# Neighbour sums of a graph network with source and operand roles exchanged, five source tiles to a group

## What was changed

The roles in the sums are exchanged: a 128 x 128 tile of counts is the weight, and 512 columns stream past it, the high and low parts of one source tile's features side by side. A destination tile has one PSUM bank, with nodes on the partitions. The ring has 11 slots of one source tile (128 x 640). TensorE takes five source tiles as a group and, within it, all five products of one destination tile before those of the next.

In the sage layers and the last one, the left transform now goes before the sums: the next layer's left and right products are taken together when a tile is finished, by three products of split high and low parts (a full-precision product before). In the first layer the left transform stays behind the sums. The loops over blocks are written out.

```diff
-        ring = sb("ring", [P, B, TB, NW])
+        ring = sb("ring", [P, SLOTS, BW])           # SLOTS = 11
-        def sums(pe, k, b, seq, w, i, dt):
-            ...
-            for a in range(TB):
-                for h in range(KD):
-                    q = 2 * w + h
-                    ...
-                    for x, part in enumerate(X):
-                        mm = pe.matmul(banks[q][:, 0:NW],
-                                       part[:, TB * i + a, h * P:(h + 1) * P].bitcast(dt),
-                                       ring[:, slot, a].bitcast(dt),
-                                       start=first and x == 0, stop=last and x == 1)
+        def slot_free(sp, m):
+            k, b, a = m // (T * B), m // T % B, m % T
+            if a < T - 1:
+                sp.wait_ge(S["pc"], (k * B + b) * (T - 1) + a + 1)
+            else:
+                sp.wait_ge(S["g"], k * T + (b + 1) * TB)
+        def add_tile(pe, k, b, i, a, dt):
+            m, n = (k * B + b) * T + a, k * T + b * TB + i
+            if i == 0:
+                pe.wait_ge(s_A[m % SLOTS], 16 * (m // SLOTS + 1))
+                if k > 0 and b == 0:
+                    pe.wait_ge(S["cp"], (k - 1) * T + a + 1)
+                    pe.wait_ge(S["vt"], (k - 1) * T + a + 1)
+            if a == 0:
+                wait(pe, S["ev"], n - TB + 1)
+            mm = pe.matmul(psum[i].rearrange("p (w c) -> p w c", w=2),
+                           ring[:, m % SLOTS, i * P:(i + 1) * P].bitcast(dt),
+                           parts[sides(k)[0]][:, :, a].bitcast(dt), start=(a == 0), stop=(a == T - 1))
+            if a == T - 1:
+                mm.then_inc(S["g"], 1)
+            elif i == TB - 1:
+                mm.then_inc(S["pc"], 1)
+        def unit(pe, k, b, u, dt):
+            i, a0 = u % TB, u // TB * TB
+            for a in range(a0, a0 + TB):
+                add_tile(pe, k, b, i, a, dt)
...
+            STEADY = {
+                "gcn": at(pr=[8, 12, 16, 19, 22], tr=[6, 10, 14, 17, 20], ta=[0, 4, 8, 12, 15], lin=[1, 5, 9, 13, 16]),
+                "sage": at(tr=[1, 5, 9, 13, 17], pr=[3, 7, 11, 15, 19]),
+                "last": at(tr=[5, 9, 13, 16, 19], pr=[7, 11, 15, 18, 21]),
+            }
...
                     def tile_step(k, b, what, i):
...
+                            for h in range(KD):
+                                xh, xl = xT_h[:, z, h].bitcast(F32R), xT_l[:, z, h].bitcast(F32R)
+                                wh, wl = w_h[:, h, cols].bitcast(F32R), w_lo[:, h, cols].bitcast(F32R)
+                                pe.matmul(to, xh, wh, start=(h == 0), stop=False)
+                                pe.matmul(to, xh, wl, start=False, stop=False)
+                                mm = pe.matmul(to, xl, wh, start=False, stop=(h == KD - 1))
+                    def block_of(k, b, dt):
+                        older, plan = ((k, b - 1), STEADY[KINDS[k]]) if b > 0 else ((k - 1, B - 1), OVER[KINDS[k - 1]])
+                        for u in range(UNITS):
+                            unit(pe, k, b, u, dt)
+                            for what, i in plan.get(u, []):
+                                tile_step(*older, what, i)
...
+                    def summed(k, b, i):                 # VectorE, straight from PSUM
+                        ch.link(v.scalar_tensor_tensor(tmp, U[:, 0:D], inv_dst[:, t:t + 1], R[:, t],
+                                                       ALU.mult, ALU.add))
+                        v.scalar_tensor_tensor(tile[:, i], U[:, D:2 * D], inv_dst[:, t:t + 1], tmp,
+                                               ALU.mult, ALU.add).then_inc(S["ev"], 1)
```

More of the change, by code:

```diff
@@ L48 @@
 NW = BW // 2
-HB = 2 * B
+SLOTS = 11
 EXACT = 2048
@@ L940, in build @@
         own = sb("own", [P, T, D])
-        w_l = sb("w_l", [P, KD, 2 * D])
-        w_r = sb("w_r", [P, KD, D])
+        w_raw, w_h, w_lo = (sb(n, [P, KD, 2 * D]) for n in ("w_raw", "w_h", "w_lo"))
         bias_l = sb("bias_l", [P, 2, D])
@@ L945, in build @@
         ident_r = sb("ident_r", [P, P])
-        ring = sb("ring", [P, B, TB, NW])
-        s_A = [sem(f"a_A{i}") for i in range(B)]
-        S = {n: sem("a_" + n) for n in "wt pc g ev lin tr xt rm r h cp sq vc v2 vt".split()}
+        ring = sb("ring", [P, SLOTS, BW])
+        s_A = [sem(f"a_A{i}") for i in range(SLOTS)]
+        S = {n: sem("a_" + n) for n in "w0 wl wt pc g ev gt gh lin u tr xh xl rm h ow cp sq vc v2 vt r".split()}
         wview = lambda W: W.rearrange("(k p) n -> p k n", p=P)
@@ L955, in build @@
         KINDS = ["gcn", "sage", "sage", "last"]
-        banks = psum[0:4]
-        high, low = [parts[0][:, 0]], [parts[0][:, 1]]
+        UNITS, EARLY = T, T - TB
         sides = lambda k: (k % 2, 1 - k % 2)
[L961 to L974, removed]
-                for h in range(KD):
[L976 to L980, removed]
@@ L1057, in _ @@
                 body(0, True)
-                sp.dma_start(w_l[:], wview(gW)).then_inc(S["wt"], 16)
-                sp.dma_start(w_r[:], wview(Wr[0])).then_inc(S["wt"], 16)
+                sp.dma_start(w_raw[:, :, 0:D], wview(Wl[0])).then_inc(S["w0"], 16)
+                sp.dma_start(w_raw[:, :, D:2 * D], wview(Wr[0])).then_inc(S["w0"], 16)
                 for q, row in enumerate((gb1, gb2)):
-                    sp.dma_start(bias_l[:, q], row.broadcast_to([P, D])).then_inc(s_bias, 16)
+                    sp.dma_start(bias_l[:, q], row.broadcast_to([P, D])).then_inc(S["w0"], 16)
                 with sp.Fori(1, NST // RS) as it:
                     body(it, False)
[L1064 to L1073, removed]
+                for m in range(EARLY + SLOTS):
+                    k = m % T * B + m // T
+                    sp.wait_ge(s_out[k % 2], 16 * (k // 2 + 1))
+                    if m >= SLOTS:
+                        slot_free(sp, m - SLOTS)
+                    load_counts(sp, m)
             @block.vector
@@ L1102, in body @@
                                         ALU.is_equal)
-                        before = words[u // 4] >> 6
+                        before = (words[u // 4] >> 6) & 127
                         if u % 4:
@@ L1144, in ahead @@
                 def ahead(dt):
[L1146 to L1152, removed]
+                    pe.wait_ge(s_turns, BK + 2)
+                    for u in range(EARLY):
+                        if u < TB:
+                            pe.wait_ge(s_high, TB)
+                            pe.wait_ge(s_low, TB)
+                        else:
+                            pe.wait_ge(s_high, u + 1)
+                            pe.wait_ge(s_low, u + 1)
+                        unit(pe, 0, 0, u, dt)
                 pe.wait_ge(s_most, 2)
@@ L1318, in build @@
         rstd = sb("rstd", [P, TB])
-        f_A = [[sem(f"f_A{z}{i}") for i in range(2)] for z in range(2)]
         with ExitStack() as ac:
[L1322 to L1327, removed]
-            rows_v = counts_v.rearrange("b p a c -> p a b c")
[L1330 to L1351, removed]
[4 rows of a table removed]
-            OUT = [[(0, 0), (0, 1)], [(0, 2), (0, 3)], [(0, 4), (0, 5)], [(0, 6), (1, 0), (1, 1)],
-                   [(1, 2), (1, 3), (1, 4)], [(1, 5), (1, 6)]]
-            LEFT = [wview(gW), wview(Wl[0]), wview(Wl[1]), wview(Wl[2])]
-            RIGHT = [wview(Wr[0]), wview(Wr[1]), wview(Wr[2]), wview(W3)]
-            BIAS = [bl[0], bl[1], bl[2], b3]
-            LINKS = {"gcn": 7, "sage": 1, "last": 5}
-            bU, bV = psum[4:6], psum[6:8]
-            width = lambda k: 2 * D if KINDS[k] == "gcn" else D
-            f_tmp = T_buf[:, 0:2 * D].rearrange("p (z c) -> p z c", z=2)
-            f = {n: sem("f_" + n) for n in "tr ev mm vc sq h rd in".split()}
@@ new lines, in build @@
+            tile = T_buf[:, 0:TB * D].rearrange("p (i c) -> p i c", i=TB)
+            xT_h, xT_l = xT[:, 0:2], xT[:, 2:4]
+            bias_r, tmp, aux, aT_row = (T_buf[:, (TB + j) * D:(TB + j + 1) * D] for j in range(4))
+            aT = aT_row.rearrange("p (k n) -> p k n", k=KD)
+            buf = lambda k, n: 0 if k == 0 else n % 2
+            bT, bL, bY = psum[5][:, 0:D], psum[6], psum[7]
+            by_half = lambda X: X.rearrange("p (k n) -> p k n", k=KD)
+            LEFT = [wview(Wl[0]), wview(Wl[1]), wview(Wl[2])]
@@ new lines, in build, with at @@
+            RIGHT = [wview(Wr[0]), wview(Wr[1]), wview(Wr[2])]
+            BIAS = [bl[0], bl[1], bl[2], b3]
+            width = lambda k: 2 * D if k < 3 else D
+            normed_before = lambda k, t: t if k == 0 else T + t
+            Y = lambda k, part, t: parts[sides(k)[1]][:, part, t]
+            def at(**steps):
+                order = {}
+                for what, units in steps.items():
+                    for i, u in enumerate(units):
+                        order.setdefault(u, []).append((what, i))
+                return order
@@ new lines, in build @@
+            V_ORDER = {
+                "gcn": "n0 l0 n1 y0 l1 n2 y1 l2 n3 y2 l3 n4 y3 l4 y4".split(),
```

(244 more changed lines are left out.)

290 lines of the change are left out of this document (83 added, 207 removed), and 4 rows, old and new, of the table LAST.

## The program it belongs to

```python
def gcn_conv(x, edge_index, W, b, n_nodes):            # block 2: relu(conv1) + conv2 of the same x
    h = x @ W
    msg = h[src] * (dinv[src] * dinv[dst])[:, None]    # with self-loops
    return jax.ops.segment_sum(msg, dst, num_segments=n_nodes) + b

def _sage_conv(x, src, dst, Wl, bl, Wr, num_nodes):    # block 3: three of them, relu between
    mean = segment_sum(x[src], dst) / max(deg, 1)
    return mean @ Wl.T + bl + x @ Wr.T

h = x @ W + b                                          # block 4
agg = segment_sum(h[col], row)  /  deg
x = _layernorm(x + block(x))                           # after each block
```

## Baseline

| | |
|---|---|
| time, median of 3 | 3272.42 us |
| the profiled execution's span | 3707.1 us |
| TensorE matmul busy | 3298.7 us (89%), 19277 instructions |
| TensorE weight load busy | 2783.2 us (75%) |
| VectorE busy | 2156.1 us (58%) |
| ScalarE busy | 1576.1 us (43%) |
| DMA, mean over the span | 163 GB/s, 605.46 MB |
| loads of the ring of counts | 250 of 800 KB, 4.3 us from issue to landing |

### One profiled run, no edit

How to read it: one execution, slowest core, us unless ns; L and a number is a source line. 1 busy time by engine, 2 the same in 40 slices (tenths; PEclk the granted TensorE clock), 3 DMA queues, 4 the chain that set the end, 5 groups by cost and what they waited for, 6 DMA issues and landing times. The chain is left out here.

```text
span 3707.1 us, 68629 instructions
## 1 busy us (share of the span) xinstructions
PE 3298.7 (89%) x19277; PEld 2783.2 (75%) x19278; DVE 2156.1 (58%) x5404; ACT 1576.1 (43%) x3210; POOL 1363.5 (37%) x1410
## 2 busy tenths in 40 slices
PE   7688888888888888888888889899999999999999
PEld 6466766777767666767676766777888999999888
DVE  7566666666666665666666668899444211124422
ACT  2344545554555444555454547777111111111244
POOL 2556666666666555666665422222000000000000
PEclk9799999999999999999999989999999999999999
DMA  4444444444444433444444368888755666666465
GB/s 159 138 124 129 129 129 130 136 132 126 134 133 134 124 119 118 129 132 132 135 125 120 97 190 254 253 263 264 228 176 176 205 210 211 205 218 203 144 206 163
DMA packets 288343, 605.46 MB, mean 163 GB/s; under 512 B 38577, under 2 KB 195850, under 8 KB 288266
## 3 DMA queue, kind: packets, MB, share of 16 engines
q1 hardware_dynamic: 170848, 321.14, 28.0%
q0 software_dynamic: 73216, 232.67, 20.7%
q10 hardware_dynamic: 44202, 50.63, 4.0%
HBM read 493.97 MB, written 110.32 MB: 163 GB/s over the span
## 5 line engine op out<-in xcount | busy, mean ns | idle before, releaser
L998 PE MATMUL bank<-ring,parts 128*128 128x320 f32 x4000 | 641.6, 316 | 5.4 <-issue 2.5
L998 PEld LDWEIGHTS bank<-ring,parts 128*128 128x128 f32 x4000 | 595.1, 188 | 16.3 <-issue 10.9
L679 PE MATMUL bank<-w2h,hidden2h 108*128 108x256 f32 x1248 | 421.0, 337 | 143.1 <-DVE rows_out L906 112.0
L624 POOL DMA_INDIRECT msgs<-rows_out,sidx x416 | 427.5, 1028 | 306.9 <-PE bank L712 157.4
L617 POOL DMA_INDIRECT p_in<-p_tab,gidx x416 | 402.1, 967 | 289.2 <-issue 125.6
L617 POOL DMA_INDIRECT q_in<-q_tab,gidx x416 | 408.7, 982 | 231.3 <-issue 116.1
L679 PE MATMUL bank<-hidden1h,w1h 128*108 128x512 f32 x936 | 422.1, 451 | 23.7 <-DVE hidden2l L867 22.0
L679 PEld LDWEIGHTS bank<-w2h,hidden2h 108*128 108x128 f32 x1248 | 248.6, 199 | 194.0 <-DVE rows_out L906 142.4
L680 PE MATMUL bank<-hidden1l,w1h 128*108 128x512 f32 x936 | 382.6, 409 | 0.1
L681 PE MATMUL bank<-hidden1h,w1l 128*108 128x512 f32 x936 | 380.0, 406 | 0.0
L681 PE MATMUL bank<-w2h,hidden2l 108*128 108x256 f32 x1248 | 366.1, 293 | 4.2 <-issue 4.1
(11 more groups left out here) (243 smaller groups left out, 6137.6 us busy)
## 6 DMA issues: line engine op xcount, KB each, us to landing
ring<-counts SPq DMA_DIRECT2D x250, 800.0 KB, 4.3
R_buf<-msgs SPq DMA_DIRECT2D x544, 130.0 KB, 3.0
counts<-cells ACTq DMA_DIRECT2D x125, 320.0 KB, 3.4
eT<-in_edge_T SPq DMA_DIRECT2D x104, 256.0 KB
p_in<-p_tab,gidx POOLq DMA_INDIRECT x416
q_in<-q_tab,gidx POOLq DMA_INDIRECT x416
msgs<-rows_out,sidx POOLq DMA_INDIRECT x416
p_tab<-p_out SPq DMA_DIRECT2D x25, 208.0 KB, 1.9
```

The costliest lines, as they stand in the source:

```text
L624: pool.indirect_dma_start(out=msgs[:], in_=rows_out[:, z, c], in_offset=None, out_offset=bass.IndirectOffsetOnAxis(ap=sidx[:, z, c:c + 1], ...
L679: pe.matmul(out, lh.bitcast(F32R), rh.bitcast(F32R), start=first, stop=False)
L998: mm = pe.matmul(banks[q][:, 0:NW], part[:, TB * i + a, h * P:(h + 1) * P].bitcast(dt), ring[:, slot, a].bitcast(dt), start=first and x == ...
```

## Forecast, written ahead of the run

TensorE was taken to set the pace in the four layers; some 14 us from the sums plus the transforms' changes made 15 to 45 us profiled, perhaps 12 to 40 real, less a few for waits: 3248 us, range 3205 to 3290.

## On the chip

Run time went down by 0.71%.

The changed kernel took 3249.43 us (median of 4 runs, 3247.67 to 3252.04) against 3272.93 us for the kernel before in the same comparison: a ratio of 0.9929, 95% interval 0.9915 to 0.9943, that is 23.5 us or 0.7% faster.

The account below looks back on a forecast made before the run.

Parts of the forecast that it names:

- TensorE's time decides: In the four layers: TensorE sets the pace, busy 197.50 of 200 us from 2900 to 3100 us.
- The exchange of roles in the sums: Sums of the layers: same number of streamed columns, 624 us becomes about 610, a gain of some 14.
- The step that was mis-sized: Sums: old products taken as 156 ns each, new ones as 245 ns, the latter read from the final stage.
- 1.36 us "or somewhat more": A tile's two full-precision transforms before the change, against about 1.46 us for six split products of 512 columns.
- even or a small gain: Transforms in the two middle layers: six split products, about 1.46 us a tile, cost the same or slightly less.
- put at 15 to 24: Transforms in the last layer: a gain of 15 to 24 us, the six split products being 256 wide.
- the loss of some 13: First layer: 13 us lost to a wider right transform and an added transposition per tile, against self-loop products that go.
- The waits: New waits for ring slots and from TensorE's fixed order of steps: a few microseconds taken off for both.
- The rival,: Load bursts arrive late; half a microsecond lost in each of 100 groups gives about 3300 us; slower had chance 0.21.

## Looking back

### Why the prediction was right

It forecast 3248 us for a measured 3249.43, as a small sum of TensorE's time in the layers. That TensorE's time decides was right. That the total came within 2 us is in part luck: the work that TensorE was spared was some 45 us (27.7 in the transforms, 6 in the sums, 15 in self-loop products that went, less 3.5 for an added transposition), well over what the prediction added up, and nearly half of it was lost again, where it allowed a few microseconds: some 17 us to waits in the first layer's tiles, 2.7 in the tail of the last block, 2 at the start of the sums.

- **The main cause.** The gain is the form of the left and right transforms. With these put back in full precision alone, and all else of the change kept, the kernel took 3270.88 us, 0.9996 of the time of before (0.9986 to 1.0005). A tile's two full-precision products of 512 columns occupy TensorE for 1.71 us and the six split ones for 1.40. A full-precision transform of 256 columns takes 0.86 us (four records of 0.215), so the transforms of all four layers add up to 193.5 us before (175 of 0.86, 25 of 1.72) and 165.8 after (25 of 1.72, 75 tiles of 1.40, 25 of 0.71): 27.7 us less. That the last layer's transform is now half as wide (1.72 to 0.71 us a tile) is no saving of its own, since the first layer's grew by the same width when each left transform moved one layer ahead. The Trainium skill, "FP8 and Floating Point Precision", section "TensorE Precision Notes", says that a true FP32 product takes four passes through the array. The trace is in keeping with it: 1.71 us for two products of 512 columns is 0.214 us for each of eight such passes, near the 0.233 us of a split product, of which a tile needs six; the trace does not list such passes singly.
- **The exchange of roles in the sums** was put at -14 us of 624. It was -6 us: 588 us before (4000 at 0.147) and 582 after (2500 at 0.233). The step that was mis-sized is the spacing, read as 156 and 245 ns, from twenty old products in a middle layer and four in the final stage, where products are spaced 147 and 233. The old stretch held some 0.18 us of the full-precision transform ahead of it, and in the final stage the first of each four products, behind a transposition, takes 0.28 us to the next start and the others 0.23. The same border made the full-precision transforms too cheap: 1.36 us "or somewhat more" for a tile that took 1.72.
- **The layers.** By these spacings the transforms gave 8 us in each middle layer, called even or a small gain, and 25 in the last, put at 15 to 24. In the first they cost 13.5 us, and the loss of some 13 was forecast for the whole layer; but the self-loop products that went give back 15 us, and the layer still lost 9.7 because of waits: with the copy described below moved ahead it took 223.6 us, 2 less than before the change. Measured as stretches, in which each layer's last five tiles fall into the next, the middle layers gave 1.8 and 13.1 us and the last 25.9.
- **The waits** were put at a few microseconds, with the right reason (a fixed order on TensorE) and the wrong size. In the first layer's tiles ScalarE copied a tile's sums only after the normalisation of the tile before, and TensorE waited 14.5 us for these copies; with the copy moved ahead in ScalarE's order the first two layers fell from 436.7 to 419.6 us and the kernel to 3230.82 us, 0.9868 of before. So the change as made keeps 23.5 us of some 40 that it could have.
- **The rival,** that five slots of the ring come free together and their loads arrive late, did not come: TensorE had no idle time in the third and last layer, at up to 241 GB/s, where 207 GB/s before the change had been taken for the rate of the loads.
- **What the grouping is for.** With one source tile at a time the kernel took 3371.08 us: the five sums of a block end together, VectorE empties a bank in some 1.2 us, TensorE waits for each, and the granted clock is 0.52 for the products that follow. With the grouping VectorE empties banks while TensorE still works on others, and in the four layers no wait of TensorE for an emptied bank is listed. Without the grouping the exchanged form would have been 100 us slower than the kernel before (one run).

### What to carry to other kernels

Exchanging the roles of a product's operands leaves the number of streamed columns as it is, and where TensorE is bound by columns it gains next to nothing (6 us of 588 here); what can gain is what comes with it, here transforms in six split products instead of two full-precision ones. When an accumulation of several banks is not double-buffered, let the banks end one after another. After a change of layout look for the copy that one engine issues behind a wait of the tile before: its place in that engine's order was worth nearly as much here as the change (17 us in the two layers, against 23.5).

### What the runs showed of the hardware

- The spacing of the reduced-precision products is proportional to their columns: 0.118 us for 256, 0.147 for 320, 0.233 for 512, that is 0.46 ns a column each, at a granted clock of 1.00 and with new weights for every product. The Trainium skill, "TensorE: Matmul & The Clock Gate", section "Wait — 56ns, not 53.3ns?", gives 215.7 ns for 512 columns; here these products took 8% more (0.233 us), while a full-precision record of 512 columns took 0.429 us, close to two of that figure.
- The granted clock fell after short waits. In the kernel with one source tile at a time it was 1.00 up to 2737 us, 0.79 over the next 5 us with five waits of 0.26 to 0.74 us between products, 0.52 over the 5 us after (1.2 GHz for nearly all of them; the six products there started within 2.73 us), and 1.00 again from 2747 us on. In the changed kernel TensorE waited 3.74 us for VectorE ahead of the tail of the last block, during which the clock fell to 1.2 GHz, where it stayed to the end of the tail:

```profile
2999.69 3.67 PE L1503 MATMUL bank<-ident_r,ring 128*128 128x128 f32 x16 [3.74 <-DVE T_buf L1667]
```

```profile
2995.60:2998.10 2.50, 0.35 (x2) 0.00 (x0) 2.02 (x5) 0.00 (x0) 0.00 (x0) 1.00 0.36 96
2998.10:3028.10 30.00, 21.13 (x90) 19.43 (x90) 15.79 (x49) 12.66 (x34) 0.00 (x0) 0.50 0.38 141
```

In the kernel before, the tail ran at 0.89 on average. The chain of VectorE and ScalarE fills the tail too; how much of the 2.7 us that it grew by is the clock was not tried.
